# V cast ahead of the normalisation in two chunks, low-rank matmuls paired on row halves, alternating accumulator banks

## The diff under test

The cast of V from PSUM (`vev`) goes ahead of the normalisation of a later chunk (`xn`) in ScalarE's order of chunks 0 and 1. The two low-rank matmuls of a chunk (128 rows each, after the linear layer's matmuls of their half) become two matmuls of 64 rows, one on each half of the rows, directly behind the scores; they now open the accumulation. For this the gated activations are copied to columns 64 and up (`top2b`), and each half of the right factor's columns is kept on its own half of the partitions, with the bias and its residue. From output chunk 11, odd chunks accumulate in the projection banks PJ0 and PJ1.

```diff
-    right_sb = A("right_sb", [128, D], BF16)
+    right_sb = A("right_sb", [128, 512], BF16)
+    lo_s = A("lo_s", [128, 512], BF16)
...
-    thtm = A("thtm", [128, 4 * 65], BF16)
+    thtm = A("thtm", [128, 4 * 128], BF16)
...
+    def lb(lo, n):
+        return PJ[n] if lo >= 11 and lo % 2 == 1 else L[n]
...
     def lin(c, n):
         for k in range(KCH):
-            TE.matmul(L[n][:, :], xnk(k, c),
+            TE.matmul(lb(c, n)[:, :], xnk(k, c),
                       wlin_sb[:, D * k + 512 * n : D * k + 512 * n + 512],
-                      start=(k == 0), stop=False)
-
-    def rightmm(c, n):
+                      start=False, stop=False)
+
+    def rightmm(c):
         o = ((c // 4) % 2) * 512 + 128 * (c % 4)
-        TE.matmul(L[n][:, :], thr[:, o : o + 128], right_sb[:, 512 * n : 512 * n + 512],
-                  start=False, stop=False)
+        for n in range(2):
+            TE.matmul(lb(c, n)[:, :], thr[64 * n : 64 * n + 64, o : o + 128],
+                      right_sb[64 * n : 64 * n + 64, :], start=True, stop=False)
...
+    def right_pair(lo):
+        if lo == 0:
+            TE.wait_ge(ac_g, 4)
+            TE.wait_ge(d_rt, 64)
+            TE.wait_ge(d_lo, 32)
+        elif lo <= 10:
+            TE.wait_ge(dv_out, 2 * lo)
+        elif lo == 11:
+            TE.wait_ge(dv_q, NCH)
+            TE.wait_ge(ac_g, NCH)
+        else:
+            TE.wait_ge(dv_out, 2 * lo - 2)
+        TE.wait_ge(ac_thr, lo // 4 + 1)
+        rightmm(lo)
+
     def lin_group(lo, n):
         if lo == 0:
             TE.wait_ge(d_wl, 16)
-            TE.wait_ge(ac_g, 3 + n)
-            TE.wait_ge(d_rt, 48)
-            TE.wait_ge(dv_rt, 1)
-        else:
-            TE.wait_ge(dv_out, 2 * lo - 1 + n)
         lin(lo, n)
-        TE.wait_ge(ac_thr, lo // 4 + 1)
-        rightmm(lo, n)
...
             scores(c)
+            if lo >= 0:
+                right_pair(lo)
             if more:
...
         for lo in range(NCH - LAG, NCH):
+            right_pair(lo)
             for n in range(2):
...
+        VE.wait_ge(dv_t2, 5 * b + 5)
+        VE.tensor_copy(t3[:, :, 64 : 64 + ER], t3[:, :, 0:ER]).then_inc(dv_th, 1)
...
             if more and lo < 0:
                 SE.wait_ge(pe_k, c + 5)
                 eexp(9 + 2 * c, PJ[1])
+                vev(c + 8, PJ[0])
             if c + 10 < NCH:
                 xn(c + 10)
             if more and lo >= 0:
                 SE.wait_ge(pe_k, c + 5)
                 eexp(9 + 2 * c, PJ[1])
-            if c + 8 < NCH:
+            if c + 8 < NCH and lo >= 0:
                 vev(c + 8, PJ[0])
```

More of the change, by code:

```diff
@@ L140, in build_core @@
     dv_one, dv_nm, ac_ln, dv_rt = sem("dv_one"), sem("dv_nm"), sem("ac_ln"), sem("dv_rt")
+    d_lo = sem("d_lo")
     dv_m, dv_q, dv_k, dv_qt, dv_ktm = (sem("dv_m"), sem("dv_q"), sem("dv_k"), sem("dv_qt"),
@@ L194, in sp_program @@
         SY.dma_start(cmat, cmat_d[:, :]).then_inc(d_cm, 16)
-        SY.dma_start(bl32[64:65, :], blin_d[:, :]).then_inc(d_bl, 16)
+        SY.dma_start(bl32[32:33, 0:512], blin_d[:, 0:512]).then_inc(d_bl, 16)
+        SY.dma_start(bl32[96:97, 0:512], blin_d[:, 512:1024]).then_inc(d_bl, 16)
         SY.wait_ge(d_wg[1], 16)
@@ L198, in sp_program @@
         load_x(11)
+        SY.wait_ge(dv_rt, 2)
+        SY.dma_start(right_sb[33:34, :], lo_s[32:33, :]).then_inc(d_lo, 16)
+        SY.dma_start(right_sb[97:98, :], lo_s[96:97, :]).then_inc(d_lo, 16)
         SY.wait_ge(d_wl, 16)
@@ L264, in pool_program @@
         GP.wait_ge(dv_ini, 1)
-        GP.dma_start(right_sb[0:ER, :], right_d[:, :]).then_inc(d_rt, 16)
-        GP.dma_start(right_sb[32:33, :], blin_d[:, :]).then_inc(d_rt, 16)
-        GP.dma_start(right_sb[64:65, :], blin_d[:, :]).then_inc(d_rt, 16)
+        for n in range(2):
+            GP.dma_start(right_sb[64 * n : 64 * n + ER, :],
+                         right_d[:, 512 * n : 512 * n + 512]).then_inc(d_rt, 16)
+            GP.dma_start(right_sb[64 * n + 32 : 64 * n + 33, :],
+                         blin_d[:, 512 * n : 512 * n + 512]).then_inc(d_rt, 16)
         xload(8)
@@ L314, in tht @@
         for ci in range(4):
-            ins = TE.transpose(T0[0:65, 128 * ci : 128 * ci + 128],
-                               thtm[:, 65 * ci : 65 * ci + 65], ident[:, :])
+            ins = TE.transpose(T0[:, 128 * ci : 128 * ci + 128],
+                               thtm[:, 128 * ci : 128 * ci + 128], ident[:, :])
         ins.then_inc(pe_tht, 1)
@@ L392, in oproj @@
         for j in range(4):
-            ins = TE.matmul(L[n][:, :],
+            ins = TE.matmul(lb(c, n)[:, :],
                             yg(c)[:, 128 * j : 128 * j + 128],
@@ L621, in top2b @@
         ins.then_inc(dv_t2, 1)
-        VE.wait_ge(dv_t2, 4 * b + 1)
+        VE.wait_ge(dv_t2, 5 * b + 1)
         VE.reciprocal(rs4[:, :], es[:, :])
@@ L625, in top2b @@
                          ALU.is_ge).then_inc(dv_t2, 1)
-        VE.wait_ge(dv_t2, 4 * b + 2)
+        VE.wait_ge(dv_t2, 5 * b + 2)
         VE.tensor_tensor(w3, w3, e3, ALU.mult).then_inc(dv_t2, 1)
-        VE.wait_ge(dv_t2, 4 * b + 3)
+        VE.wait_ge(dv_t2, 5 * b + 3)
         VE.tensor_tensor(g3, w3, rs4[:, :].unsqueeze(2).to_broadcast([128, 4, E]),
                          ALU.mult).then_inc(dv_t2, 1)
-        VE.wait_ge(dv_t2, 4 * b + 4)
+        VE.wait_ge(dv_t2, 5 * b + 4)
         if b > 0:
             VE.wait_ge(pe_tht, b)
+        t3 = thtm[:, :].rearrange("p (c w) -> p c w", c=4)
         for r in range(R):
             ins = VE.tensor_tensor(
-                thtm[:, :].rearrange("p (c w) -> p c w", c=4)[:, :, E * r : E * r + E],
+                t3[:, :, E * r : E * r + E],
                 tg_sb[:, :].rearrange("p (c w) -> p c w", c=4)[:, :, E * r : E * r + E],
                 g3, ALU.mult)
-        ins.then_inc(dv_th, 1)
+        ins.then_inc(dv_t2, 1)
+        VE.wait_ge(dv_t2, 5 * b + 5)
+        VE.tensor_copy(t3[:, :, 64 : 64 + ER], t3[:, :, 0:ER]).then_inc(dv_th, 1)
     def outv(lo, n):
@@ L643, in outv @@
         VE.wait_ge(pe_o, 2 * lo + n + 1)
-        VE.tensor_tensor(ro(lo)[:, 512 * n : 512 * n + 512], L[n][:, :],
+        VE.tensor_tensor(ro(lo)[:, 512 * n : 512 * n + 512], lb(lo, n)[:, :],
                          ro(lo)[:, 512 * n : 512 * n + 512], ALU.add).then_inc(dv_out, 1)
@@ L651, in dve_program @@
         VE.memset(thtm[:, :], 0.0).then_inc(dv_ini, 1)
-        VE.memset(thr[:, :], 0.0)
         VE.memset(S_blk[:, :], 0.0)
@@ L655, in dve_program @@
         VE.wait_ge(dv_ini, 2)
-        VE.memset(thtm[:, :].rearrange("p (c w) -> p c w", c=4)[:, :, 32:33], 1.0)
-        VE.memset(thtm[:, :].rearrange("p (c w) -> p c w", c=4)[:, :, 64:65], 1.0)
+        VE.memset(thtm[:, :].rearrange("p (c w) -> p c w", c=4)[:, :, 32:34], 1.0)
+        VE.memset(thtm[:, :].rearrange("p (c w) -> p c w", c=4)[:, :, 96:98], 1.0)
         VE.memset(vtm[:, :].rearrange("p (c w) -> p c w", w=65)[:, :, 64:65],
@@ L700, in dve_program @@
         stats(9)
[L701 to L704, removed]
+        VE.wait_ge(d_bl, 32)
+        VE.wait_ge(d_rt, 64)
+        for p in (32, 96):
+            VE.tensor_tensor(lo_s[p : p + 1, :], bl32[p : p + 1, 0:512], right_sb[p : p + 1, :],
+                             ALU.subtract).then_inc(dv_rt, 1)
         top2b(0)
@@ L839, in threv @@
             SE.wait_ge(pe_o, 8 * (b - 2) + 8)
-        SE.copy(thr[0:65, (b % 2) * 512 : (b % 2) * 512 + 512],
-                T0[0:65, 0:512]).then_inc(ac_thr, 1)
+        SE.copy(thr[:, (b % 2) * 512 : (b % 2) * 512 + 512],
+                T0[:, 0:512]).then_inc(ac_thr, 1)
     def act_program():
@@ L882, in act_program @@
         xn(9)
-        SE.wait_ge(dv_rt, 1)
+        SE.wait_ge(dv_rt, 2)
         for c in range(NCH):
```

## The computation

```python
xn = _layernorm(x)
# linear attention, H = 8 heads of 64
q, k = phi(xn @ W_Q.T), phi(xn @ W_K.T)          # phi = elu + 1
v = xn @ W_V.T
S = g * S + outer(k_t, v_t); z = g * z + k_t     # a scan over t
y = (S q_t) / (z q_t + 1e-6)
attn = (y * sigmoid(xn @ W_g_w.T + W_g_b)) @ W_O.T
# linear layer with a top-2 mixture of low-rank terms: E = 8 experts, rank R = 4
scores = softmax(xn @ gate_w.T); weights, idx = top_k(scores, 2)
base = xn @ W_lin.T + b_lin
t = einsum('nd,nkdr->nkr', xn, left[idx])
lora = sum(weights * einsum('nkr,nkro->nko', t, right[idx]))
out = x + attn + base + lora
```

## Where the time went without the edit

| what | before |
|---|---|
| time, median of 3 runs | 275.44 us (274.59 to 276.38) |
| the profiled execution: its own time | 274.57 us |
| its span on the slowest core | 273.5 us |
| TensorE (PE) busy | 246.5 us, 90% of the span |
| VectorE (DVE) busy | 163.1 us, 60% |
| ScalarE (ACT) busy | 79.8 us, 29% |
| TensorE in the chain that ended last | 79% of the span |
| mean granted TensorE clock, every core | 0.994 |

### One profiled run, no edit

The page is one execution under the profiler, slowest core; times in us unless marked ns, Lnnn a source line. Parts: engine busy times, 40 slices in busy tenths (PEclk is TensorE's granted clock), DMA queues, the critical chain, the costliest instruction groups (busy, mean ns, idle before and its releaser), DMA issues.

```text
span 273.5 us, 5427 instructions; the slowest of 8 cores (271.3 to 273.5 us)
## 1 busy us (share of the span) xinstructions
PE 246.5 (90%) x1768; PEld 125.5 (46%) x1768; DVE 163.1 (60%) x421; ACT 79.8 (29%) x132; POOL 60.6 (22%) x96
## 2 busy tenths in 40 slices
PE   0259996999695999999999999999999999999995
PEld 0234443544352555454555555455445545454442
DVE  5755493875637556666465547455575776776622
ACT  2756836465433233332432222112111111000000
POOL 0672000130505130505050300303122121333000
PEclk9999999999989999999999999999999999999999
DMA  6999999999990004021221213041322122333113
GB/s 154 227 154 243 249 167 252 186 177 197 315 326 30 2 2 155 0 105 51 79 77 78 79 55 101 0 157 53 102 79 79 77 78 79 141 109 138 79 79 151
DMA packets 9213, 33.25 MB, mean 122 GB/s; under 512 B 1345, under 2 KB 1601, under 8 KB 8930
## 3 DMA queue, kind: packets, MB, share of 16 engines
q1 hardware_dynamic: 6626, 22.27, 23.7%
q0 software_dynamic: 2560, 10.64, 20.5%
HBM read 32.00 MB, written 8.39 MB: 148 GB/s over the span
## 4 chain that ended last, share of the span: by engine, by line
PE 79%; DVE 6%; issue 5%; ACT 4%; DMA 3%; POOL 1%; SPq 0%; ACTq 0%; DVEq 0%; POOLq 0%
PE PJ L328 25%; PE L L350 20%; PE L L393 10%; PE PJ L321 6%; DMA x_sb<-x 3%; PE L L321 3%; PE L L356 3%; PE T L299 2%; PE L L328 2%; PE SY L342 2%; ACT xn_tm L796 2%; PE SY L365 1%; PE T L335 1%; DVE bn L570 1%; PE T L307 1%
## 5 line engine op out<-in xcount | busy, mean ns | idle before, releaser
L350 PE MATMUL L<-wlin_sb,xnfm 128*128 128x512 bf16 x256 | 60.5, 379 | 0.0
L286 POOL TENSOR_SCALAR S_blk<-S_sb,small_s 128x260 bf16<-128x260 f32 x30 | 28.9, 976 | 87.5 <-DVE S_sb L751 87.5
L350 PEld LDWEIGHTS L<-wlin_sb,xnfm 128*128 128x128 bf16 x256 | 24.4, 98 | 28.3
L393 PE MATMUL L<-wo_sb,ygfm 128*128 128x512 bf16 x128 | 32.9, 379 | 0.0
L328 PE MATMUL PJ<-xnfm,wq_sb 128*128 128x512 bf16 x112 | 28.1, 397 | 3.0 <-ACT vtm L808 3.0
L644 DVE TENSOR_TENSOR ro_sb<-L,ro_sb 128x512 f32<-128x512 f32 x32 | 22.0, 686 | 13.2 <-PE L L393 13.0
L820 ACT ACTIVATE e_sb<-PJ 128x512 bf16<-128x512 f32 x28 | 16.5, 593 | 44.6 <-PE PJ L328 43.8
L587 DVE TENSOR_SCALAR e_sb<-e_sb 128x512 bf16<-128x512 bf16 x32 | 9.4, 294 | 32.2 <-ACT e_sb L820 32.2
L796 ACT ACTIVATE xn_tm<-x_sb,nmr,rstd 128x1024 bf16<-128x1024 f32 x16 | 19.9, 1241 | 29.0 <-POOL nmr L245 27.4
L328 PE MATMUL PJ<-xnfm,wk_sb 128*128 128x512 bf16 x112 | 26.7, 380 | 1.5 <-ACT vtm L808 1.5
L328 PE MATMUL PJ<-xnfm,wg_sb 128*128 128x512 bf16 x112 | 26.5, 379 | 0.0
(11 more groups left out here) (109 smaller groups left out, 329.8 us busy)
## 6 DMA issues: line engine op xcount, KB each, us to landing
ro_sb<-x SPq DMA_DIRECT2D x16, 512.0 KB, 3.6
out<-ro_sb SPq DMA_DIRECT2D x15, 512.0 KB, 2.8
x_sb<-x SPq DMA_DIRECT2D x10, 512.0 KB, 8.9
x_sb<-x POOLq DMA_DIRECT2D x6, 512.0 KB, 20.0
wlin_sb<-wlin POOLq DMA_DIRECT2D x1, 2048.0 KB, 40.5
wv_sb<-wv POOLq DMA_DIRECT2D x2, 512.0 KB, 10.3
wq_sb<-wq POOLq DMA_DIRECT2D x2, 512.0 KB, 16.5
wk_sb<-wk POOLq DMA_DIRECT2D x2, 512.0 KB, 24.3
```

Source lines behind the costliest of these rows:

```text
L286: GP.tensor_scalar(S_blk[:, :].rearrange("p (q w) -> p q w", q=4)[:, :, 65 * e : 65 * e + 65], S_sb[:, :].rearrange("p (q w) -> p q w", q= ...
L350: TE.matmul(L[n][:, :], xnk(k, c), wlin_sb[:, D * k + 512 * n : D * k + 512 * n + 512], start=(k == 0), stop=False)
L393: ins = TE.matmul(L[n][:, :], yg(c)[:, 128 * j : 128 * j + 128], wo_sb[:, D * j + 512 * n : D * j + 512 * n + 512], start=False, stop=(j = ...
```

## Expected

TensorE was taken to bound the kernel; 3.0 us of waits, 1.5 of clock and 3.2 of overlap sum to 7.7 us off 275.4, giving 267.7 us. It predicted 267.8 us, range 266.0 to 270.6.

## On the chip

Faster: a run takes 3.1% less time than it did.

The changed kernel takes 266.99 us (median of 4 runs, 266.71 to 267.18) against 275.78 us of the kernel before in the same comparison (4 runs, 274.59 to 276.38): ratio 0.9686, 95% interval 0.965 to 0.9721. A second comparison on another chip gave 267.26 us against 274.75 us: ratio 0.972, interval 0.9675 to 0.9764. The forecast was 267.8 us. The 8.8 us of the first comparison and the 7.5 us of the second differ mainly in the kernel before.

A forecast was written before the change was run, and what follows sets the result against it.

The forecast's parts named there:

- The waits for the cast of V: Thin slots, chunks 0 and 1: with the cast ahead of the normalisation, both 1.5 us query-projection waits vanish, 3.0 us.
- The clock: Eight query matmuls after the first wait took 3.46 us against 1.89; shorter idle should avoid the drop, 1.5 us, less certain.
- The pairs: Full chunks: low-rank matmuls on two row halves overlap, a pair about 0.23 us; 16 pairs 3.7 against 6.9 us, 3.2 saved.
- The additions that the pair must now wait for: Gate projection, transposes and scores cover both output additions of the chunk before; from chunk 11 alternate banks remove the wait.
- The way to the other side: Pairs do not overlap, each adding weight load and wait: 11 us against 3.0 saved, clock drop staying, 280 us; slower 0.02.

## Afterwards

### Why the prediction was right

The main cause of the gain is the order of two operations on ScalarE. With the cast of V moved ahead of the normalisation alone, the kernel took 269.92 us against 274.75 us of the kernel before on the same chip, 4.8 of the 7.5 us that the whole change brought there (267.26 us). The other 2.7 us are the overlap of the paired low-rank matmuls: with both matmuls of a pair on the same row half the whole change took 269.87 us, as much as the order alone. Each of the forecast's three terms (3.0 us of waits, 1.5 us of clock, 3.2 us of overlap) came from the cause that it named, the last somewhat smaller.

**The waits for the cast of V: forecast 3.0 us.** Right. The cast stood behind a normalisation that had to wait for statistics, and the query projection twice waited 1.5 us for the bank that the cast frees. After the change the wait was left only in the preamble (three times and 4.5 us before, once and 1.5 us after). The normalisation was not later for it: it started 10.9 us after the first query matmuls of chunk 0 in both kernels (72.16 - 61.26 and 71.43 - 60.52 us), as the cast lies in what was idle time.

**The clock: forecast 1.5 us, "less certain".** Right, and the runs show why. In the profiled execution before, eight query matmuls took 3.2 to 3.6 us instead of 1.89 us once on every core. With the order put back in the changed kernel that group returned on all eight cores and the kernel took 271.47 us; with TensorE kept busy through the same waits by added matmuls, no core had such a group, and the kernel took 269.65 us. The 1.8 us between them are the clock. With the order on ScalarE alone changed, and in the whole change, no core of any execution had a mean clock under 0.998. The forecast tied the drop to the first wait, as it lay there on core 1; on three cores of the kernel before it followed the second. That changes nothing in the sum, since each core paid once in this execution.

**The pairs: forecast 3.2 us, measured 2.7 us.** The mechanism was right: with both matmuls on the same row half, in the same place, they held TensorE 0.43 us instead of 0.22 and the kernel took 269.87 us. The size was a little too large. The forecast took a pair at 0.23 us throughout, and its own row does not give that: the eight score matmuls on alternating row halves, 1024 columns in all, took 0.33 us, against 0.43 us one after another. That is overlap in part; by the same proportion a pair would hold 0.33 us, and 16 pairs would save 1.6 us. That the overlap came out nearly full was luck in part. The traces give 0.22 us in most chunks, but 0.28 for the first (which follows the scores too; why it is longer stays open) and 0.32 for the two at the end, which come straight after matmuls of all 128 rows; at the end the next matmuls take 0.10 us more as well. The sum of all pairs is 3.8 + 0.2 = 4.0 us against 6.9 us before, which is 2.9 us. The Trainium skill ("TensorE: Matmul & The Clock Gate", Part 3) says that when a matmul's contraction fills only a part of the array's rows, several matmuls can run concurrently in the array, each with its own tile position; the 0.22 against 0.43 us agree.

**The additions that the pair must now wait for: forecast no wait.** Right, but only together with the banks. The waits of TensorE after the change list no output addition. With one set of banks throughout, the pair waited 2.5 us for them in all and the kernel took 270.09 us: up to chunk 11 the gate projection (1.73 us) lies between the last output matmul and the pair and covers the addition, and after that too little is left to cover it.

**The way to the other side**, pairs that do not overlap, with exposed waits, would have been 280 us. Even the two kernels that take the overlap or the banks away stayed at 269.87 and 270.09 us, under the kernel before.

### What to carry to other kernels

When an engine in program order frees a buffer late, look at what is queued ahead of the eviction: an operation that still waits for something else can go behind it. Here that cost nothing, as the cast (0.59 us) fitted into the wait of the normalisation, which had 3.59 us left. A short wait of TensorE should be priced with the matmuls after it, as their duration shows whether the clock fell: here two waits of 1.5 us cost 4.8 us. Moving a matmul earlier in an accumulation moves the time at which its bank must be free; check what covers the addition that empties the bank in the last chunks, where there is no projection work left: here that would have cost 2.8 to 3.1 us.

### What had not been expected

In the profiled execution of the kernel before the clock drop comes once per core and not once per wait, and its place differs between the cores. The query groups of chunks 1 and 2 in its timeline, core 4 (the waits are the same as on core 1, where the first group was the slow one):

```profile
71.95 1.89 PE L328 MATMUL PJ<-xnfm,wq_sb 128*128 128x512 bf16 x8 [1.52 <-ACT vtm L808]
...
84.78 3.41 PE L328 MATMUL PJ<-xnfm,wq_sb 128*128 128x512 bf16 x8 [1.49 <-ACT vtm L808]
```

The stretch of 6 us around the slow group has a granted clock of 0.72, and the same stretch of the kernel whose waits were filled with added matmuls has 1.00. The first row is the kernel before, core 1 (start and end of the stretch, its length, the busy time of PE, PEld, DVE, ACT and POOL with counts, PEclk, the DMA share, GB/s):

```profile
72.00:78.00 6.00, 4.48 (x28) 2.11 (x26) 1.62 (x3) 2.87 (x5) 2.51 (x3) 0.72 1.01 337
```

and this one the changed kernel with the order on ScalarE put back and the waits filled, core 3:

```profile
72.00:78.00 6.00, 5.88 (x48) 2.98 (x42) 2.60 (x5) 4.22 (x7) 2.15 (x3) 1.00 1.00 330
```

The mean of 0.72 over the stretch is a mix of the two levels, 2.4 and 1.2 GHz: in the slow group the weight loads follow each other every 0.43 us (75.14, 75.57, 75.99 us on core 1), twice the 0.22 us that a matmul of 512 columns holds TensorE elsewhere. The Trainium skill ("TensorE: Matmul & The Clock Gate", Part 1) says that the gate which follows TensorE's activity has only two settings, half rate and full rate; the 0.43 against 0.22 us agree. What decides which of the two waits brings the clock down on a core stays open: the waits before both are alike, and no run here set them apart.

Once per core is not a rule either. In 14 further executions of the kernel before, 102 of 112 cores have a mean clock of 0.994, six have 1.000 and four 0.988, twice as far below full speed. Each of these four was the slowest core of its execution, and these are the four longest of the 14 (275.45 to 276.71 us; the others 273.8 to 275.01 us). It looks as if a core can pay at both waits or at neither, but no trace of these executions is left that would show it. So the change also takes away a part of the spread: the slowest core sets the time, and in eight executions the changed kernel stayed within 266.71 to 267.67 us.
